# Turning a unit's score maxima in one round and moving them under the queries by small transfers, in a two-layer attention and expert kernel

### What is the reference?

```python
q = (layernorm(x) @ q_w + q_b)                 # 2048 x 16 heads x 16
k, v = context @ k_w + k_b, context @ v_w + v_b  # 1601 x 16 heads x 16
attn = softmax(einsum('bhnd,bhmd->bhnm', q * scale, k), axis=-1)
out = einsum('bhnm,bhmd->bhnd', attn, v)
x = x + out @ proj_w + proj_b
```

### What does the change do?

One round per unit replaces the three. The 48 columns of parts (16 of each kind) are turned by two transposes, copied by one ScalarE instruction to a staging tile, and moved by three transfers to rows 96, 97 and 98 of the query stack. The maxima run three key tiles further ahead: in key tiles 10 to 12 of unit u TensorE takes the first 14 items of unit u+2, and the round of unit u+1 starts at tile 10. The six loads of a query stack are issued one after another, each waiting for the one before, and in the third unit of a block; the loads of the second layer's key stack go two at a time. The jobs in between (query projection, gate, expert output) are moved by one or more tiles.

```diff
+    TURN = 10
+    ITEMS = [(1, 1, 1, 1, 1)] * TURN + [(1, 1, 1, 1, 0), (1, 1, 1, 1, 1), (1, 1, 1, 1, 1)]
+    AHEAD = sum(map(sum, ITEMS[TURN:]))
-    ROUNDS = [(0, 2), (2, 1), (3, 1)]
...
+            def stack_q(vb, apart=True):
...
                 for r, part in enumerate(QPART):
+                    if apart and r > 0:
+                        sp.wait_ge(s_qstack, 96 * vb + 16 * r)
                     sp.dma_start(Qs[HD * r:HD * (r + 1), q0:q0 + H * 512].rearrange("p (h q) -> p h q", h=H),
                                  q_scr[part, :, b * 512:(b + 1) * 512].rearrange("(h d) q -> d h q", d=HD)).then_inc(s_qstack, 16)
+
+            def move_rows(u):
...
+                sp.wait_ge(s_mcopy, u + 1)
+                for r in range(3):
+                    sp.dma_start(Qs[MAXROW + r:MAXROW + r + 1, h0:h0 + 4 * 512].rearrange("r (n q) -> r n q", n=16),
+                                 mrows[16 * r:16 * (r + 1), u % 2, :]).then_inc(s_mrow, 16)
...
+            for u in range(NU):
+                vb, g = u // G, u % G
+                if g == 2 and vb + 1 < NB:
+                    stack_q(vb + 1)
+                if u == FIRST_SWAP:
+                    swap_k(u, 0)
...
+                if g == 1 and vb + 1 < NB:
+                    store_q(vb + 1)
...
+                if u + 1 < NU:
+                    move_rows(u + 1)
...
+            def turn_max(u):
                 take_misc()
+                pe.wait_ge(s_mp, u + 1)
+                turned = ps[:, MISC, :].bitcast(BF16)
+                for c0 in range(0, 48, COLS):
+                    c1 = min(c0 + COLS, 48)
+                    ins = pe.transpose(turned[c0:c1, 0:P], mparts[:, u % 2, c0:c1], identb[:, :])
                 ins.then_inc(s_mT, 1)
+                leave_misc(s_mcopy, mcopy_seen)
...
+                n = AHEAD
 
                 def items(place):
                     nonlocal n
+                    v = u + 1 if kt < TURN else u + 2
+                    if v < NU:
                         for _ in range(ITEMS[kt][place]):
+                            max_item(v // G, v % G, n)
                             n += 1
...
                     if kt == 0:
+                        pe.wait_ge(s_mrow, 48 * (u + 1))
                     score(vb, g, kt, 0)
...
-                        turn_max(2)
...
-                    if kt in (10, 11) and more:
-                        turn_max(kt - 10)
+                    if kt == TURN and more:
+                        turn_max(u + 1)
...
+            def copy_rows(u):
+                act.wait_ge(s_mT, u + 1)
+                if u >= 2:
+                    act.wait_ge(s_mrow, 48 * (u - 1))
+                act.activation(mrows[0:48, u % 2, :], ps[0:48, MISC, :].bitcast(BF16)[:, 0:P], ACT.Copy).then_inc(s_mcopy, 1)
...
-                    if kt in (11, 12) and more:
-                        max_rows((u + 1) // G, (u + 1) % G, kt - 11)
+                    if kt == TURN + 1 and more:
+                        copy_rows(u + 1)
```

More of the change, by code:

```diff
@@ L86, in build_two_layers @@
     KPART = [0, 1, 2, 0, 1, 0]
-    ITEMS = [(2, 1, 2, 0, 2), (1, 0, 1, 2, 0), (1, 1, 1, 1, 1), (1, 1, 1, 1, 1), (1, 1, 1, 1, 1), (1, 1, 1, 1, 1), (1, 1, 1, 1, 0), (2, 1, 1, 1, 0), (2, 1, 1, 1, 1), (1, 1, 1, 1, 1), (1, 1, 1, 1, 0), (1, 2, 1, 1, 1), (1, 1, 1, 0, 0)]
+    TURN = 10
+    ITEMS = [(1, 1, 1, 1, 1)] * TURN + [(1, 1, 1, 1, 0), (1, 1, 1, 1, 1), (1, 1, 1, 1, 1)]
     assert sum(map(sum, ITEMS)) == 64
-    ROUNDS = [(0, 2), (2, 1), (3, 1)]
-    ROUND_OF = [0, 0, 1, 2]
-    NR = len(ROUNDS)
+    AHEAD = sum(map(sum, ITEMS[TURN:]))
     def bank_of(n):
@@ L121, in build_two_layers @@
     WGR_UNIT = 12
-    KJOB = {(0, 2): (0, 3, 5), (0, 3): (1, 3, 5), (1, 3): (2, 8, 9), (2, 3): (3, 8, 9)}
-    VPAIR = {(0, 4): 0, (0, 6): 1, (0, 8): 2, (2, 7): 3, (3, 7): 4, (6, 8): 5, (10, 8): 6}
+    KJOB = {(0, 2): (0, 3, 5), (0, 3): (1, 3, 5), (1, 3): (2, 7, 9), (2, 3): (3, 7, 9)}
+    VPAIR = {(0, 4): 0, (0, 6): 1, (0, 8): 2, (2, 7): 3, (3, 7): 4, (5, 8): 5, (9, 8): 6}
     def rows(kt):
@@ L177, in build_two_layers @@
         rden = sb("denominators", [P, 4, 4])
-        mpart = sb("max_of_chunks", [P, NR, 8, 4])
-        mwork = sb("max_work", [P, NR, 3, 8])
-        mparts = sb("max_parts", [P, NR, 8, 3], BF16)
+        mpart = sb("max_of_chunks", [P, 2, 16, 4])
+        mwork = sb("max_work", [P, 2, 3, 16])
+        mparts = sb("max_parts", [P, 2, 3 * 16], BF16)
+        mrows = sb("max_rows", [P, 2, P], BF16)
         st = sb("ln_stats", [P, 2, 4, 6])
@@ L294, in build_two_layers @@
         s_mT = sem("max_parts_transposed")
-        s_mrow = sem("max_rows_written")
+        s_mcopy = sem("max_rows_copied")
+        s_mrow = sem("max_rows_moved")
         s_sc = sem("scores_multiplied")
@@ L387, in stack_k @@
                 for b, part in enumerate(KPART):
+                    if layer == 1 and b in (2, 4):
+                        sp.wait_ge(s_kstack[g], 96 + 16 * b)
                     sp.dma_start(ks[HD * b:HD * (b + 1), 4 * g:4 * g + 4, :],
@@ L397, in _, with store_q @@
             jparts, jst = Count(), Count()
-            def stack_q(vb):
+            def store_q(vb):
                 b = vb % QB
@@ L406, in stack_q @@
                 sp.wait_ge(s_jst, jst.next(48))
+            def stack_q(vb, apart=True):
+                b = vb % QB
                 q0 = (vb & 1) * (H * 512)
                 for r, part in enumerate(QPART):
+                    if apart and r > 0:
+                        sp.wait_ge(s_qstack, 96 * vb + 16 * r)
                     sp.dma_start(Qs[HD * r:HD * (r + 1), q0:q0 + H * 512].rearrange("p (h q) -> p h q", h=H),
                                  q_scr[part, :, b * 512:(b + 1) * 512].rearrange("(h d) q -> d h q", d=HD)).then_inc(s_qstack, 16)
+            def move_rows(u):
+                vb, g = u // G, u % G
+                h0 = (vb & 1) * (H * 512) + 4 * g * 512
+                sp.wait_ge(s_mcopy, u + 1)
+                for r in range(3):
+                    sp.dma_start(Qs[MAXROW + r:MAXROW + r + 1, h0:h0 + 4 * 512].rearrange("r (n q) -> r n q", n=16),
+                                 mrows[16 * r:16 * (r + 1), u % 2, :]).then_inc(s_mrow, 16)
             def store_k1(n):
@@ L424, in _ @@
             stack_k(0, 1)
-            stack_q(0)
+            store_q(0)
+            stack_q(0, apart=False)
             sp.wait_ge(s_ones, 32)
@@ L452, in store_x @@
                 sp.dma_start(out_dram[:, 4 * b:4 * b + 4, :], xs[:, 4 * b:4 * b + 4, :]).then_inc(s_xout, 16)
[L454 to L476, removed]
@@ new lines, in swap_k @@
+            def swap_k(u, old):
+                if old == 0:
+                    sp.wait_ge(s_jst, jst.now())
+                sp.wait_ge(s_sc, 4 * KT * u)
+                stack_k(1, old)
+            FIRST_SWAP = G * (QB - 1) + 1
+            move_rows(0)
+            for u in range(NU):
+                vb, g = u // G, u % G
+                if g == 2 and vb + 1 < NB:
+                    stack_q(vb + 1)
+                if u == FIRST_SWAP:
+                    swap_k(u, 0)
+                if g == 1 and vb == 4:
+                    sp.wait_ge(s_pj, 2 * QB)
+                    sp.dma_start(wo[:, :, :], L1_xattn_Wo.rearrange("(c p) n -> p c n", p=P)).then_inc(s_wo2, 16)
+                if g == 1 and vb > QB:
+                    store_x(vb - QB - 1)
+                if g == 2 and vb > QB:
+                    store_normed(vb - QB - 1)
+                if (vb, g) in KJOB and KJOB[vb, g][1] < 6:
+                    store_k1(KJOB[vb, g][0])
+                if g == 1 and vb + 1 < NB:
+                    store_q(vb + 1)
+                    if vb == 2:
+                        sp.wait_ge(s_jt, NC * (JOBS.index(("q", 3)) + 1))
+                        sp.dma_start(wq[:, :, :], L1_xattn_Wq.rearrange("(c p) n -> p c n", p=P)).then_inc(s_wq2, 16)
+                if u + 1 < NU:
+                    move_rows(u + 1)
+                if (vb, g) in KJOB and KJOB[vb, g][1] >= 6:
+                    store_k1(KJOB[vb, g][0])
+                if FIRST_SWAP < u < FIRST_SWAP + G:
+                    swap_k(u, u - FIRST_SWAP)
@@ L577, in add_expert_bias, with max_parts @@
                 ins.then_inc(s_x2, 1)
[L579 to L595, removed]
+            z16 = zero[:, 0:1].broadcast_to([P, 16])
+            def max_parts(u):
+                pool.wait_ge(s_mm, u + 1)
+                if u >= 2:
+                    pool.wait_ge(s_mT, u - 1)
+                m, a, b = (mwork[:, u % 2, n, :] for n in range(3))
+                high, middle, low = (mparts[:, u % 2, 16 * n:16 * (n + 1)] for n in range(3))
+                link(pool.tensor_tensor(high, z16, m, ALU.subtract))
+                link(pool.tensor_tensor(a, m, high, ALU.add))
+                link(pool.tensor_tensor(middle, z16, a, ALU.subtract))
+                link(pool.tensor_tensor(b, a, middle, ALU.add))
+                pool.tensor_tensor(low, z16, b, ALU.subtract).then_inc(s_mp, 1)
             for n in range(4):
@@ L605, in _ @@
```

(131 more changed lines are left out.)

### Where does the old version spend its time?

One profiled execution on the slowest core, in us unless ns is written; L12 is line 12 of the kernel. 1 busy time (PEld: TensorE's weight loads), 2 busy tenths in 40 slices (PEclk: granted clock), 3 DMA queues, 4 the chain that ended last, 5 costly groups with the idle time before them and its releaser, 6 DMA issues.

```text
span 1806.5 us, 50943 instructions
## 1 busy us (share of the span) xinstructions
PE 1642.6 (91%) x21860; PEld 767.6 (42%) x21860; DVE 1260.1 (70%) x2832; ACT 1086.3 (60%) x2032; POOL 392.0 (22%) x945
## 2 busy tenths in 40 slices
PE   5699899989998999899999999998999972599997
PEld 3334344434344444344344434443444421376665
DVE  3288788978797889788888888997889815422211
ACT  3147677766776777677777777776777860112221
POOL 5012110220222022202321231022000201133432
PEclk8679999999999999999999999999999985699999
DMA  6930300030004001522030031004000012034431
GB/s 132 138 71 2 54 19 20 3 54 3 19 2 60 2 4 29 82 30 35 19 37 3 3 46 33 2 2 78 2 3 13 14 53 87 24 83 128 107 106 21
DMA packets 55833, 73.40 MB, mean 41 GB/s; under 512 B 5482, under 2 KB 48369, under 8 KB 55474
## 3 DMA queue, kind: packets, MB, share of 16 engines
q1 hardware_dynamic: 49464, 61.75, 17.8%
q0 software_dynamic: 6144, 8.39, 2.6%
HBM read 50.47 MB, written 19.66 MB: 39 GB/s over the span
## 4 chain that ended last, share of the span: by engine, by line
PE 78%; DVE 8%; issue 7%; ACT 3%; POOL 3%; DMA 1%; POOLq 0%; SPq 0%; DVEq 0%
PE ps L849 18%; PE ps L867 18%; PE ps L821 17%; PE ps L1078 6%; PE ps L1097 6%; PE ps L686 5%; DVE max_of_chunks L1393 5%; ACT probs_or_context L1185 2%; PE ps L832 1%; POOL parts L539 1%; PE ps L706 1%; PE ps L727 1%; PE ps L877 1%; ACT query_stack L1172 1%; DVE ln_stats L1314 1%
## 5 line engine op out<-in xcount | busy, mean ns | idle before, releaser
L1393 DVE TENSOR_REDUCE max_of_chunks<-ps 128x1 f32<-128x401 f32 x2048 | 1048.1, 568 | 239.2 <-PE ps L821 229.2
L1185 ACT ACTIVATE probs_or_context<-ps 128x512 f32<-128x512 f32 (+1 forms) x1664 | 885.5, 598 | 338.6 <-PE ps L849 333.2
L821 PE MATMUL ps<-key_stack,query_stack 96*32 96x401 bf16 x8192 | 725.5, 345 | 23.7 <-issue 18.6
L849 PE MATMUL ps<-query_stack,key_stack 99*32 99x512 bf16 x6528 | 665.3, 385 | 18.3 <-issue 10.7
L867 PE MATMUL ps<-probs_or_context,values_and_ones 128*32 128x512 f32 (+1 forms) x3328 | 452.5, 607 | 3.2 <-issue 2.4
L821 PEld LDWEIGHTS ps<-key_stack,query_stack 96*32 96x32 bf16 x8192 | 244.0, 96 | 386.7 <-DVE max_of_chunks L1393 247.3
L849 PEld LDWEIGHTS ps<-query_stack,key_stack 99*32 99x32 bf16 x6528 | 198.7, 97 | 252.7 <-ACT probs_or_context L1185 97.4
L591 POOL TENSOR_TENSOR max_parts<-zero_column,max_work 128x4 bf16<-128x4 f32 (+1 forms) x96 | 20.0, 208 | 840.8 <-DVE max_work L1398 840.8
L867 PEld LDWEIGHTS ps<-probs_or_context,values_and_ones 128*32 128x32 f32 (+1 forms) x3328 | 91.6, 110 | 69.8 <-ACT probs_or_context L1185 18.2
L1078 PE MATMUL ps<-query_stack,key_stack 128*128 128x512 f32 x256 | 114.2, 600 | 0.7 <-ACT query_stack L1274 0.7
L1279 ACT ACTIVATE key_stack<-ps,bias_columns 128x512 f32<-128x512 f32 x64 | 44.0, 687 | 117.4 <-PE ps L1078 117.4
(11 more groups left out here) (167 smaller groups left out, 907.6 us busy)
## 6 DMA issues: line engine op xcount, KB each, us to landing
key_stack<-in_L_ffn_W_dram SPq DMA_DIRECT2D x16, 1024.0 KB, 8.5
query_stack<-q_parts_scratch SPq DMA_DIRECT2D x48, 256.0 KB, 9.2
key_stack<-k_parts_scratch SPq DMA_DIRECT2D x48, 200.1 KB, 8.9
q_parts_scratch<-parts SPq DMA_DIRECT2D x24, 256.0 KB, 2.6
k_parts_scratch<-key_stack SPq DMA_DIRECT2D x2, 1200.8 KB, 11.0
k_parts_scratch<-parts SPq DMA_DIRECT2D x9, 256.0 KB, 2.9
out_dram<-x_resident SPq DMA_DIRECT2D x4, 512.0 KB, 8.2
normed_tokens_scratch<-x_normed SPq DMA_DIRECT2D x4, 512.0 KB, 3.5
```

Of the source, the lines that this page charges most:

```text
L821: ins = pe.matmul(ps[c0:c0 + COLS, bank, 0:MC], Qs[0:MAXROW, q0 + c0:q0 + c0 + COLS], ks[0:MAXROW, h, m0:m0 + MC], start=True, stop=True, ...
L849: ins = pe.matmul(ps[c0:c1, SCB + bank, :], ks[0:ROWS, h, kt * P + c0:kt * P + c1], Qs[0:ROWS, q0:q0 + 512], start=True, stop=True, tile_p ...
L1185: act.activation(probs[0:r, par, j, :], ps[0:r, SCB + bank_of(4 * kt + j)[0], :], ACT.Exp, scale=SCALE).then_inc(s_exp, 1)
L1393: dve.tensor_reduce(mpart[:, r, (n - first) // 4, n % 4:n % 4 + 1], ps[:, bank_of(n)[0], 0:MC], AX.X, ALU.max).then_inc(s_mx, 1)
```

### How long did it take before?

| what | value |
|---|---|
| profiled execution | 1808.24 us, span 1806.5 us |
| TensorE busy | 1642.6 us (91%) |
| VectorE busy | 1260.1 us (70%) |
| ScalarE busy | 1086.3 us (60%) |
| GpSimd busy | 392.0 us (22%) |
| chain that ended last | PE 78%, DVE 8%, issue 7%, ACT 3%, POOL 3% |

### What was expected?

TensorE was taken to bound the attention stage, VectorE close behind. Savings of 1.4 + 0.7 + 0.6 = 2.7 us a unit, less 0.4 and 0.6, net 1.7 us over 31 units, 53 us: 1756 us, range 1730 to 1792.

### Faster or slower?

Change in run time: -3.3%.

The changed kernel takes 1747.16 us (median of four runs, 1743.08 to 1753.15) against 1808.07 us before: ratio 0.9672, interval 0.9639 to 0.9705, some 60 us less. From the start of the first exponentials of each unit (units 4 to 30), a block's first unit went only from 42.1 to 41.6 us, its second from 44.3 to 42.0, its third from 43.1 to 39.3 and its fourth from 41.6 to 40.1. A gain of 14 transposes in every unit would be spread evenly; this one is not, though jobs that moved from one unit to another blur the comparison. In the profiled executions the attention stage, from the first exponential to the last, fell from 1360.8 to 1297.8 us, while its start moved from 111.5 to 117.8 us: 78 maxima are made before it instead of 64.

The account below looks back on a forecast made before the run.

Parts of the forecast that it names:

- first term: Attention stage, TensorE: 14 fewer small transposes a unit at 0.10 us each save 1.4 us a unit.
- TensorE sets the pace, VectorE close behind: Attention stage: TensorE paces at about 43 us a unit; VectorE's 64 maxima cost 32.9 us a unit, ScalarE has slack.
- 0.6 us a unit that the prediction gave back for VectorE's pace: Attention stage: VectorE keeps all its reductions and ends more waits as TensorE quickens, costing 0.6 us a unit.
- second term: Ahead of the small transposes: TensorE's wait, nearly always for GpSimd's parts, mostly goes, saving 0.7 us a unit.
- third term: Start of a unit: the ScalarE row copy that TensorE waited for leaves the path, saving 0.6 us a unit.
- exposed row transfers: Unit's first score: it waits for three small transfers, expected mostly hidden, with perhaps 0.4 us a unit showing.
- a load alone would be shorter than the 9.3 us: Query loads: six at once shared the transfer engines, so each alone should take less than 9.3 us.
- risk of the new order: Six sequential query loads keep 9.3 us each; seven blocks stall 16 us each, giving about 1837 us; chance of slower 0.11.

### Why the total was right and its first term wrong

The forecast was 1756 us, from TensorE work saved; the kernel takes 1747.16. The main cause of the gain is that TensorE no longer stalls twice in a block of queries and no longer runs at half clock afterwards. In the kernel before, it stood 18.1 us for nothing that the profile names ("issue"), which is read as instructions whose fetch came late behind six query loads issued at once, and 14.7 us for maxima parts that GpSimd made only after a query part; eleven stretches of 3.41 us at half clock followed, worth about half of their 37.5 us, 19. That is an estimate of 52 us from the trace. With the loads in sequence and GpSimd's order alone put right in the kernel before, it took 1757.61 us, 0.9696 of the time beside it, against 0.9672 of the whole change. The remaining 0.24%, within the intervals, is the net of the single round, the copies, the moved rows and jobs, the key loads two at a time and the maxima run ahead. In the profiled executions it is a difference of two things: beyond the two stalls the attention stage became another 13.5 us shorter, and it starts some 7 us later, with 14 more maxima made ahead of it. The transposes are not where the 13.5 us come from (below); which of the other edits gave them was not tried. Nor is the sequence of the loads alone what keeps the fetch going in the changed kernel: with its loads at once again it lost about 7 us and not 31, so their new place or the rest of the schedule does most of it; which, is open. The waits for parts went with the query projection two key tiles earlier: in the trace GpSimd is done with the query part 5.00 us before the maxima are joined. That move was not tried by itself either.

Point by point:

- "TensorE sets the pace, VectorE close behind" held. In a plain stretch of the kernel before, tiles with no other jobs (1296.49 to 1315.00 us), both are full, 18.51 and 18.03 of 18.51 us:

```profile
1296.49:1315.00 18.51, 18.51 (x308) 7.62 (x308) 18.03 (x39) 14.21 (x29) 1.65 (x8) 1.00 0.01 3
```

- The first term of the sum, 14 transposes at 0.10 us or 1.4 us a unit (43 us in all), failed. Putting 14 back into the changed kernel cost nothing that can be seen (0.9669 against 0.9672 of the time before). The step from work to time failed: their busy time did fall, from 36.7 to 6.1 us in 300 to 1420 us, but that was not time of the kernel. By the traces the transposes ran beside other matmuls and in time in which TensorE would otherwise have waited, for VectorE's maxima (weight loads' waits for them fell from 220.7 to 209.2 us when the transposes came back) and for the moved rows (from 8.6 to 3.0 us). The 0.6 us a unit that the prediction gave back for VectorE's pace was the right thought and less than half the size: it would have had to take nearly all of the 1.4 us.
- The second term, 0.7 us a unit for parts or 0.7 times 31 = 22 us, came near for another reason than was given. The prediction spread it over the units and over the single round; the cost is mainly a stall of 2.1 us in one unit of four, behind a query part on GpSimd and mostly followed by half clock. Putting the parts first on GpSimd took off 26 us, although only 14.7 us of the idle time went.
- The third term, 0.6 us a unit for the row copy on the path, was not tried by itself; with it, and every transpose, kept and only the stalls removed, the kernel came within 0.24%. At most it is part of the 13.5 us by which the stage is shorter still, 0.4 us a unit with all that else was changed.
- The exposed row transfers were put at 0.4 us a unit. They landed in 1.8 us (median), and TensorE waited 4.9 us for them in all, its weight loads 8.6: less than the 12 us forecast.
- That a load alone would be shorter than the 9.3 us held: 4.3 us, six in sequence 26 us, which fits into the time they have. What the prediction missed is that the loads at once had a cost to remove. It read them only as a risk of the new order. In the kernel before, putting them in sequence took off 31 us alone. In the changed schedule it is worth less: loads at once there cost about 7 us, with intervals that overlap.
- So the total was close by luck: a term that gave nothing that can be seen (43 us of transposes) stood in for a gain that was not in the sum at all (the "issue" stalls with their clock, 31 us when removed alone); the wait for parts was the one large term that came near.

The trace of the kernel before shows what 20.9 us between two instruction packets (361.2 and 382.1 us) did: TensorE worked until 380.8 us, then stood 4.95 us. The Trainium skill, "Runtime: NRT & Kernel Launch", section "Instruction fetch mechanics", says that instructions come in blocks of 16 KiB by a DMA queue of the sequencer's own, and that the cost is mostly hidden. The packets of 16 KB agree; that it stays hidden holds in the changed kernel, which has no "issue" wait in the stage, and nearly so in the kernel before with its loads in sequence (2.8 us), but not there with six loads at once (18.1 us). The Trainium skill, "DMA: Bandwidth & Descriptors", section "Queues, rings and completion order", says that each transfer engine goes round-robin between its queues packet by packet; by that rule a fetch would slip in early and sequence would gain nothing. The spacing of 20.9 us and the 31 us of the loads put in sequence speak against relying on it here, though in some bursts of other runs a packet did come 5 to 10 us in.

### What carries over to other kernels?

Look for "issue" waits of the busiest engine just after a burst of transfers, and compare the spacing of the instruction packets within and outside it; a load that has time to spare may be issued piece by piece. On an in-order helper engine put short work that the busiest engine needs soon ahead of long work that itself still waits. Before counting removed work as gained time, ask which engine would have paced that stretch anyway.

### What did the runs show of the hardware?

In the kernel before, 11 of TensorE's 13 stalls behind query loads and query parts, 1 to 5 us each, were followed by 3.41 us at a granted clock of 0.50, so they cost more than their own length: with 32.8 us of such waits removed the attention stage was 49.5 us shorter. It is no fixed rule: with the query loads in sequence only three of seven stalls of 2.1 us were followed by such a stretch. Six loads of 256 KB at once took 16 us and kept the instruction queue's packets, otherwise 8.1 us apart, up to 21.5 us apart; the same six one after another took 26 us, and of 18.1 us of "issue" waits in the kernel before 2.8 us were left. Why some bursts let an instruction packet through stays open.
